# Two attention blocks and a routed feed-forward: biases split on GpSimd, keys spread first, a layer norm ahead of two maxima, and the last gathers taken tile by tile

## The chip, the cores and the metric

One core of a Trainium2 chip runs the whole program. The metric is the device time of one execution in microseconds; three runs of the kernel before were timed, and their median is what the change is compared with. TensorE does matrix products and transposes into PSUM, VectorE and ScalarE work on PSUM and SBUF, GpSimd works on SBUF only and issues indirect DMAs, and SyncE (SP) issues most of the other DMAs.

## The reference

The input x has 8 sequences of 256 tokens with 128 channels, so 2048 tokens. Two blocks follow each other.

```python
x = _layernorm(x + _L0_attn_ref(x, ...), axis=-1)   # block A: 16 query heads of 8, one key and value head, rotary, causal
x = _layernorm(x + _L0_ffn_ref(x, ...), axis=-1)    # block B, and out

# block B
h = x + _attention(_rmsnorm(x, g1), wq, wk, wv, wo)  # 16 query heads of 64, 4 key heads, rotary, causal
return h + _moe(_rmsnorm(h, g2), router_w, router_b, w1, w2, w3)

# _moe: every token takes one of 8 experts (the larger number of its two admitted choices)
logits = xf @ router_w + router_b
h = jax.nn.gelu(xf @ w2e * (xf @ w1e), approximate=False)
slot = jnp.where(tmask[..., None] > 0, y[:, None, :], xf[:, None, :])
out = jnp.einsum('tkD,tk->tD', slot, scores)
```

Both attentions add biases or scales from small vectors: block A adds bq, bk, bv to its projections and bo to its output, and the router adds router_b.

## The kernel before

A token tile is 128 tokens; there are 16, two for each sequence. The program is a software pipeline over steps from FIRST = -4 to 7. Each stage works on one sequence per step, and `AHEAD` says how many steps ahead it runs: PA (project and rotate block A), MA (its row maxima), SA (its scores and values), TA (its output, residual and layer norm), PB, MB, SB and TB the same for block B, the last with routing. All engines walk the steps in the same order. Transposes, projections and maxima go through a ring of four PSUM banks (`RING`), filled in the order of a list that is written out by hand; the first three steps have lists of their own (`OPENING`). A bank is filled again once its reader has freed it.

**The opening.** In step -4 sequence 0 is turned, projected (`project_a`, L857) and rotated on VectorE (`rotate_a`, L1470 to L1478). GpSimd spreads the rotated values (`spread_a`, L619): queries go to `qz` as high part, high part and low part (L624, L627), keys to four strips of `kz` (L631, L632). TensorE transposes the keys (`turn_keys_a`, L895) and then the queries (`turn_queries_a`, L886); both wait on the semaphore `kz_in`, which the last instruction of the spread raises. VectorE copies the turned keys (`first_keys_a`, L1487), ScalarE the turned queries (L2085). Then `second_step` begins: TensorE waits for the inputs, the tables, the output weights and the biases, and forms twelve blocks of maxima (`form_maxima_a`, L913), each reduced by VectorE (L1428). The maxima are turned (L924), negated by ScalarE and laid as a row beside the queries by a DMA on SP (`row_of_max_a`, L544). Scores (L815) wait for that row.

The biases of all products are kept as three bfloat16 parts in `bias3`, which one product with ones adds (L872 for the projections). `split_biases` (L1626) makes them on VectorE in seven instructions, each waiting for the one before; it is the first thing in VectorE's `second_step`. In step -4 GpSimd, after its spread, clears `kdiag` and `zeros` (L709, L710); SP then fills 2 MB of DRAM with those zeros (L517).

**The fourth step** (FIRST + 3 = -1) is the first that takes the general order. VectorE's part of it reads in this order: residual of block A and its statistics, four reductions of block B's maxima (`maxima(s, 2, 6)`), the layer norm with its Newton step (`layernorm_a`, L1400 to L1531), the normed input of block B (`normed`, L1622). TensorE then turns that input (L775), ScalarE copies it as `xb_hi`, VectorE subtracts it (`split_x`, L1540) and TensorE projects (L1088).

**The end.** Expert outputs go to DRAM by slot, and GpSimd gathers them back by token tile with one indirect DMA for each (L677). VectorE adds them to the kept sums (`add_outputs`, L1930), takes statistics (`statistics`, L1937), and `variance` and `layernorm` finish with ScalarE's help. Tiles are taken in groups, `GATHERS`: 0 to 4, 5 to 9, 10 to 12, 13 to 15. The last group waits for all three of its gathers on one semaphore of `yg_last`. SP writes each finished group (L589).

## Time and profile before

| | before |
|---|---|
| median of three runs | 505.92 us |
| lowest, highest | 505.67, 510.81 us |
| profiled execution | 507.95 us |
| its span, first to last instruction | 506.1 us |
| mean granted clock of TensorE in it | 0.96 |

The profiled execution is one of its own, 2.0 us above the median; what lies around its span is 1.85 us. All rows come from it, and their times are counted from the start of the span.

### The profile page before, as it was taken

Reading aid. Unit: us, or ns where it says so; the run is one execution under the profiler, and the core shown is the slowest. Engines: PE = TensorE matmul, PEld = TensorE weight load, DVE = VectorE, ACT = ScalarE, POOL = GpSimd, SP = SyncE. Lnnn points to the kernel's source line nnn. Section 1 sums busy time; section 2 is a strip of 40 time slices with the busy share of each in tenths; the row PEclk is TensorE's granted clock in tenths of the full one; section 3 lists DMA queues with packets and bytes.
Section 4 is the critical chain, followed back from the end, with each engine's and each line's share of the span. In section 5 each row is a group of like instructions: output and inputs, shape, how many; then the busy total and the mean of one; then the engine's idle time right before and its main releaser. Section 6 shows DMA issues by size and latency. Waiting matters only on the chain.

```text
span 506.1 us, 8720 instructions
## 1 busy us (share of the span) xinstructions
PE 434.0 (86%) x3133; PEld 255.5 (50%) x3133; DVE 366.9 (72%) x1022; ACT 233.3 (46%) x440; POOL 166.1 (33%) x210
## 2 busy tenths in 40 slices
PE   3667885999999999999999999989888988889930
PEld 1433544554455645655564656546444536566620
DVE  1757688867895897788679868847985646765785
ACT  1142633385376358527643852754253331544432
POOL 6113340330242042324122431403413566061541
PEclk9979799799999999999999999999999999999985
DMA  7600000000003002100300030030071145023223
GB/s 212 215 2 1 3 2 0 3 1 1 1 4 85 2 3 52 35 2 4 85 1 4 3 84 3 3 85 1 3 219 34 41 98 172 1 84 101 73 69 99
DMA packets 19048, 23.94 MB, mean 47 GB/s; under 512 B 2454, under 2 KB 15326, under 8 KB 18110
## 3 DMA queue, kind: packets, MB, share of 16 engines
q1 hardware_dynamic: 15260, 18.27, 13.4%
q0 software_dynamic: 1648, 4.07, 2.9%
q10 hardware_dynamic: 2098, 1.05, 0.8%
q8 instruction: 26, 0.43, 0.4%
q14 instruction: 16, 0.13, 0.1%
HBM read 16.79 MB, written 6.28 MB: 46 GB/s over the span
## 4 chain that ended last, share of the span: by engine, by line
PE 58%; DVE 19%; ACT 4%; DMA 4%; issue 3%; POOL 2%; SPq 0%; POOLq 0%; DVEq 0%
PE ps_r L1063 8%; PE ps_r L1088 6%; PE ps_r L936 5%; PE ps_st L1027 5%; PE ps_st L1340 4%; PE ps_r L1076 4%; PE ps_r L831 3%; PE ps_r L913 3%; ACT pt L2049 3%; PE ps_r L767 2%; DVE rmax L1428 2%; PE ps_r L1360 2%; PE ps_r L1042 2%; DVE qbuf L1579 2%; DVE rmax_a L1428 2%
## 5 line engine op out<-in xcount | busy, mean ns | idle before, releaser
L648 POOL TENSOR_TENSOR qkr<-qkr,prod 128x512 f32<-128x512 f32 (+1 forms) x48 | 52.5, 1098 | 156.4 <-DVE prod L1567 156.2
L1428 DVE TENSOR_REDUCE rmax_a<-ps_r 128x2 f32<-128x512 f32 (+1 forms) x96 | 62.0, 684 | 23.4 <-PE ps_r L913 23.3
L1428 DVE TENSOR_REDUCE rmax<-ps_r 128x2 f32<-128x512 f32 (+1 forms) x96 | 62.3, 683 | 18.8 <-PE ps_r L1042 14.3
L2049 ACT ACTIVATE pt<-ps_st 128x1024 f32<-128x1024 f32 x48 | 46.9, 1019 | 26.9 <-PE ps_st L1027 26.9
L684 POOL TENSOR_TENSOR oT<-pvb,oT 128x1024 f32<-128x1024 f32 x14 | 32.9, 2372 | 70.6 <-DMA oT<-inv_dram 70.6
L2040 ACT ACTIVATE pt<-ps_st 128x1024 f32<-128x1024 f32 x48 | 46.6, 1024 | 14.6 <-PE ps_st L815 14.4
L1063 PE MATMUL ps_r<-pt,vb 128*64 128x512 f32 x192 | 48.2, 608 | 0.8 <-ACT pt L2049 0.5
L2131 ACT ACTIVATE pvb<-ps_r 128x512 f32<-128x512 f32 x32 | 19.0, 596 | 64.2 <-PE ps_r L1063 63.9
L1027 PE MATMUL ps_st<-qbuf,kbuf 64*128 64x512 f32 x288 | 39.8, 408 | 0.0
L913 PE MATMUL ps_r<-kq_a 128*128 128x512 f32 x84 | 35.5, 475 | 4.6 <-DVE bias L1635 3.7
L767 PE MATMUL ps_r<-cbt 128*128 128x256 bf16 (+1 forms) x96 | 30.7, 319 | 0.0
L1027 PEld LDWEIGHTS ps_st<-qbuf,kbuf 64*128 64x128 f32 x288 | 25.2, 184 | 9.6 <-issue 5.4
L1564 DVE TENSOR_TENSOR qkr<-ps_r,cft 128x512 f32<-128x512 f32 (+1 forms) x48 | 28.4, 592 | 0.9 <-PE ps_r L1088 0.9
L1042 PE MATMUL ps_r<-kbuf,qbuf 128*128 128x512 f32 x64 | 27.6, 488 | 0.0
L936 PE MATMUL ps_r<-wob,oT 128*128 128x128 f32 x224 | 27.0, 276 | 0.3 <-issue 0.3
L831 PE MATMUL ps_r<-pt,va 128*32 128x512 f32 x192 | 24.8, 619 | 2.8 <-DVE kbuf L1584 2.1
L913 PEld LDWEIGHTS ps_r<-kq_a 128*128 128x128 f32 x84 | 16.2, 204 | 21.7 <-issue 11.5
L936 PEld LDWEIGHTS ps_r<-wob,oT 128*128 128x128 f32 x224 | 26.2, 192 | 1.1 <-issue 1.0
L1098 PE MATMUL ps_r<-cft,qkr 128*128 128x128 f32 x160 | 24.4, 293 | 2.3 <-DVE prod L1567 1.2
L1579 DVE TENSOR_TENSOR qbuf<-ps_r,qbuf 128x512 fp32r<-128x512 f32 x32 | 20.7, 685 | 6.3 <-ACT qbuf L2149 6.3
L657 POOL DMA_INDIRECT xs_dram<-x_all,sidx x14 | 13.9, 990 | 29.7 <-DVE sidx L1870 14.7
L677 POOL DMA_INDIRECT pt<-ys_dram,gidx x16 | 15.2, 952 | 23.1 <-DMA ys_dram<-qkr 16.1
(257 smaller groups left out, 903.0 us busy)
## 6 DMA issues: line engine op xcount, KB each, us to landing
oT<-inv_dram SPq DMA_DIRECT2D x14, 512.0 KB, 5.7
xs_dram<-pvb SPq DMA_DIRECT2D x1, 2048.0 KB
pt<-in_L_ffn_w SPq DMA_DIRECT2D x2, 1024.0 KB, 7.7
ys_dram<-qkr SPq DMA_DIRECT2D x14, 128.0 KB, 1.8
qkr<-xs_dram POOLq DMA_DIRECT2D x4, 256.0 KB, 6.4
x_all<-in_L_attn_x ACTq DMA_DIRECT2D x1, 896.0 KB, 6.2
pvb<-xs_dram POOLq DMA_DIRECT2D x3, 256.0 KB, 4.5
out<-x_all SPq DMA_DIRECT2D x1, 640.0 KB, 3.9
```

Of the source, the lines that this page charges most:

```text
L648: nc.gpsimd.tensor_tensor(part, part, prod[:, (3 * t + i) % 2, 0:w], ALU.add).then_inc(add_in, 1)
L684: ins = nc.gpsimd.tensor_tensor(oT[:, k], pvb[(s - 1) % 2][:, k, :, :].rearrange("p t (g c) -> p t g c", g=G), oT[:, k], ALU.mult)
L767: nc.tensor.matmul(o[:, :, P * (i >= 4):], ident_b, qmask.unsqueeze(1).broadcast_to([P, heads, P]), start=True, stop=False, skip_group_che ...
L831: mm = nc.tensor.matmul(o[RG * a:RG * (a + 1), :], va[n % 2][:, kt, :], pt_a(kind)[:, 4 * a:4 * a + 4, :], start=i == 0, stop=i == len(blo ...
L913: nc.tensor.matmul(o, q, k, start=True, stop=True).then_inc(full, 1)
L936: mm = nc.tensor.matmul(o[:, 0:C], of, wob[:, j, :], start=j == 0, stop=j == H // 2 - 1)
L1027: mm = nc.tensor.matmul(o[2 * half + b], k, q, start=False, stop=ql, tile_position=(DB * b, 0))
L1042: mm = nc.tensor.matmul(o, qhi[1 - u][:, i - 4, P:], kdiag[1 - u][:, i % 2, :, :], start=False, stop=True, skip_group_check=True)
L1063: mm = nc.tensor.matmul(o[DB * b:DB * (b + 1), :], vb[s % 2][:, kt, hk, :], pt_b(kind)[:, G * hk:G * (hk + 1), :], start=j == 0, stop=j == ...
L1428: nc.vector.tensor_reduce(heads_of(i), ps_r[:, b, :].rearrange("p (h k) -> p h k", h=4 if i < 4 else 2), AX.X, ALU.max).then_inc(free[b], 1)
L2040: nc.scalar.activation(pt_a(kind)[:, 8 * half:8 * half + 8, :], ps_st[:, c % 2, :, :].rearrange("p b (h t) -> p (b h) t", h=4), ACT.Exp, s ...
L2049: nc.scalar.activation(pt_b(kind)[:, 8 * half:8 * half + 8, :], ps_st[:, c % 2, :, :].rearrange("p b (h t) -> p (b h) t", h=4), ACT.Exp, s ...
```

## The change

Four edits, all of order or of the engine that does the work; no arithmetic changes.

- `split_biases` moves from VectorE, where it was first in the second step, to GpSimd, at the end of the first step behind the memsets. TensorE's wait for it moves from the head of its second step to just ahead of the projection that uses the biases.
- For sequences 0 and 1 `spread_a` writes the keys' strips first and raises a new semaphore, `keys_in`, on which the keys' transposes wait; the queries follow and raise `kz_in`.
- In the fourth step VectorE reduces two of block B's maxima ahead of the layer norm and two behind it, where it reduced all four ahead.
- The last three gathers raise a semaphore each. VectorE takes sums and statistics of tiles 13 and 14, then those of tile 15.

```diff
@@ spread_a
+                def spread_keys(done):
+                    for i in (0, 2):
+                        nc.gpsimd.tensor_copy(places[:, :, :, DA * i:DA * (i + 1)], hi_k)
+                    nc.gpsimd.tensor_tensor(places[:, :, :, DA:2 * DA], one, hi_k, ALU.subtract).then_inc(done, 1)
+
+                if n < 2:
+                    spread_keys(keys_in)
                 nc.gpsimd.tensor_tensor(qz[:, :, :, 2 * DA:3 * DA], both[:, :, 0:H, :], high[:, :, 0:H, :],
                                         ALU.subtract)
                 for i in range(2):
-                    nc.gpsimd.tensor_copy(qz[:, :, :, DA * i:DA * (i + 1)], high[:, :, 0:H, :])
...
+                    ins = nc.gpsimd.tensor_copy(qz[:, :, :, DA * i:DA * (i + 1)], high[:, :, 0:H, :])
+                if n < 2:
+                    ins.then_inc(kz_in, 1)
+                else:
+                    spread_keys(kz_in)
+
+            def split_biases():
+
+                pool.wait_ge(first_bias, 48)
+                pool.wait_ge(late_bias, 32)
+                nc.gpsimd.tensor_copy(bias3[:, :], bias[:, :]).then_inc(bias_in, 1)
+                pool.wait_ge(bias_in, 2)
+                for k, rows in enumerate((slice(RG, 2 * RG), slice(2 * RG, P), slice(2 * RG, P))):
+                    nc.gpsimd.tensor_tensor(bias[rows, :], bias[rows, :], bias3[rows, :], ALU.subtract).then_inc(bias_in, 1)
+                    pool.wait_ge(bias_in, 2 * k + 3)
+                    nc.gpsimd.tensor_copy(bias3[rows, :], bias[rows, :]).then_inc(bias_in, 1)
+                    pool.wait_ge(bias_in, 2 * k + 4)
@@ GpSimd, first step
                     nc.gpsimd.memset(zeros, 0.0).then_inc(zx_in, 1)
+                    split_biases()
@@ GpSimd, end
-            for part in range(2):
-                for k in range(*GATHERS[2 + part]):
-                    gather(k, 1, yg_last[part])
+            for k in range(*GATHERS[2]):
+                gather(k, 1, yg_three)
+            for i, k in enumerate(range(*GATHERS[3])):
+                gather(k, 1, yg_final[i])
@@ TensorE, turn_keys_a
-                pe.wait_ge(kz_in, s + AHEAD["PA"] + 1)
+                if s < FIRST + 2:
+                    pe.wait_ge(keys_in, s + AHEAD["PA"] + 1)
+                else:
+                    pe.wait_ge(kz_in, s + AHEAD["PA"] + 1)
@@ TensorE, second_step
-                pe.wait_ge(bias_in, BIAS_OPS)
                 form_maxima_a(s, 0, 8)
                 turn_maxima_a(s, 0)
                 turn_input_a(s)
                 form_maxima_a(s, 8, 12)
+                pe.wait_ge(bias_in, BIAS_OPS)
                 project_a(s)
@@ VectorE, second_step
-                split_biases()
                 maxima_a(s, 0, 12)
@@ VectorE, step
-                maxima(s, 2, 6)
+                early = s == FIRST + 3
+                maxima(s, 2, 4 if early else 6)
                 own_maxima_a(s, 4, 6)
                 if "TA" in on:
                     layernorm_a(s)
                 if "PB" in on:
                     normed(n, x1_all[:, NT * n:NT * (n + 1), :])
+                if early:
+                    maxima(s, 4, 6)
                 own_maxima_a(s, 6, 7)
@@ VectorE, end
+            def last_outputs(first, end):
+
+                lo = GATHERS[3][0]
+                for k in range(first, end):
+                    dve.wait_ge(yg_final[k - lo], 16)
+                    ins = V.scalar_tensor_tensor(z_all[:, k, :], yg[1][:, k - PASSES[1][0], :], wy[:, k:k + 1],
+                                                 z_all[:, k, :], ALU.mult, ALU.add)
+                link(ins)
+                for k in range(first, end):
+                    ins = V.bn_stats(fstat[:, k, :], z_all[:, k, :])
+                link(ins)
...
-            add_outputs(3)
-            statistics(3)
+            last_outputs(13, 15)
+            last_outputs(15, 16)
             variance(2)
             layernorm(2)
```

## Rows read from the trace of the kernel before

**Rows 1.** The page: busy time of the engines, and TensorE's clock in 40 slices.
```profile
PE 434.0 (86%) x3133; PEld 255.5 (50%) x3133; DVE 366.9 (72%) x1022; ACT 233.3 (46%) x440; POOL 166.1 (33%) x210
...
PEclk9979799799999999999999999999999999999985
```

**Rows 2.** Timeline, GpSimd: start, us, line op, count, idle before and its releaser.
```profile
10.72 0.72 POOL L624 TENSOR_TENSOR flat<-qkr_a,hr 128x256 f32<-128x256 f32 x1 [1.95 <-DVE hr L1478]
11.38 0.73 POOL L627 COPY flat<-hr 128x256 f32<-128x256 f32 x2
12.06 0.41 POOL L631 COPY kz<-hr 128x64 f32<-128x64 f32 x2
12.44 0.32 POOL L632 TENSOR_TENSOR kz<-qkr_a,hr 128x64 f32<-128x64 f32 x1
...
14.47 0.53 POOL L710 MEMSET pvb<- 128x512 f32 x1
```

**Rows 3.** Timeline, TensorE, 12 to 28 us.
```profile
12.81 0.90 PE L895 MATMUL ps_r<-cft,kz 128*128 128x128 f32 x3 [3.95 <-POOL kz L632]
13.50 1.91 PE L886 MATMUL ps_r<-cft,flat 128*128 128x128 f32 x8
19.13 3.91 PE L913 MATMUL ps_r<-kq_a 128*128 128x512 f32 x8 [3.71 <-DVE bias L1635]
...
25.73 0.30 PE L872 MATMUL ps_r<-bias,ones 128*128 128x288 bf16 x1
...
27.70 0.43 PE L797 MATMUL ps_st<-cbt 32*32 32x512 bf16 x16
```

**Rows 4.** Timeline, ScalarE, the last copy of turned queries.
```profile
15.45 0.60 ACT L2085 ACTIVATE kq_a<-ps_r 128x512 fp32r<-128x512 f32 x1 [0.26 <-PE ps_r L886]
```

**Rows 5.** Stretches: length, busy PE, PEld, DVE, ACT, POOL, clock, DMA share, GB/s.
```profile
15.00:16.00 1.00, 0.42 (x2) 0.02 (x1) 0.99 (x2) 0.74 (x2) 0.00 (x0) 1.00 0.00 0
...
22.00:23.00 1.00, 1.00 (x3) 0.41 (x2) 1.00 (x3) 0.00 (x0) 0.00 (x0) 1.00 0.10 35
```

**Rows 6.** Timeline, SP: its two DMAs of the row of maxima.
```profile
23.74 4.90 SPq L544 DMA_DIRECT2D kq_a<-nega  x2
```

**Rows 7.** DMA view, opening: issuer, count, KB, us from issue to landing.
```profile
wob<-in_L_ffn_wo SPq DMA_DIRECT2D x1, 512.0 KB, 6.3
```

**Rows 8.** Timeline, VectorE, fourth step.
```profile
83.52 2.45 DVE L1428 TENSOR_REDUCE rmax<-ps_r 128x4 f32<-128x512 f32 x4
85.89 0.15 DVE L1400 TENSOR_TENSOR root_a_a<-root_a_r 128x4 f32<-128x4 f32 x1
...
89.38 0.42 DVE L1540 TENSOR_TENSOR xb_lo<-ps_r,xb_hi 128x256 fp32r<-128x256 f32 x1 [1.20 <-ACT xb_hi L2112]
```

**Rows 9.** Timeline, TensorE: the normed input turned, third and fourth step.
```profile
55.92 0.44 PE L775 MATMUL ps_r<-cft,xn 128*128 128x128 f32 x2 [1.81 <-DVE xn L1622]
...
88.24 0.69 PE L775 MATMUL ps_r<-cft,xn 128*128 128x128 f32 x2 [4.05 <-DVE xn L1622]
```

**Rows 10.** Timeline, ScalarE, fourth step: the root's last instruction.
```profile
84.39 0.21 ACT L2071 ACTIVATE root_a_r<-root_a_ln 128x4 f32<-128x4 f32 x1
```

**Rows 11.** Timeline, GpSimd: the gather of the tile before the last.
```profile
494.07 0.94 POOL L677 DMA_INDIRECT pt<-ys_dram,gidx  x1 [0.30 <-issue]
```

**Rows 12.** DMA view at 494.0 to 494.2 us, the same gather.
```profile
pt<-ys_dram,gidx POOLq DMA_INDIRECT x1, 3.8
```

**Rows 13.** Timeline, VectorE, end.
```profile
497.64 0.60 DVE L1960 TENSOR_SCALAR x_all<-x_all,kz 128x128 f32<-128x128 f32 x2
499.43 0.88 DVE L1930 SCALAR_TENSOR_TENSOR x_all<-pt,kz,x_all 128x128 f32<-128x128 f32 x3 [1.19 <-DMA pt<-ys_dram,gidx]
500.34 0.68 DVE L1937 BATCH_NORM_STATS2 kz<-x_all 128x6 f32<-128x128 f32 x3
```

**Rows 14.** The chain that ended last: start, us, what.
```profile
90.24 2.56 PE ps_r L1088 x6
...
96.99 1.66 PE ps_r L1088 x6
```

More of the change, by code:

```diff
@@ L407, in build @@
         yg_even_odd = [sem("yg_even"), sem("yg_odd")]
-        yg_last = [sem("yg_last0"), sem("yg_last1")]
+        yg_three = sem("yg_three")
+        yg_final = [sem("yg_final0"), sem("yg_final1"), sem("yg_final2")]
         fin_in, fin_act = sem("fin_in"), sem("fin_act")
@@ L433, in build @@
         kz_in = sem("kz_in")
+        keys_in = sem("keys_in")
         blocks_zero = sem("blocks_zero")
@@ L623, in spread_a @@
                 high = hr[:, :, :].bitcast(F32).rearrange("p t (h d) -> p t h d", d=DA)
+                places = kz[:, :, 0:P].rearrange("p t (a r) -> p t a r", a=4)
+                one, hi_k = (x[:, :, H:, :].broadcast_to([P, NT, 4, DA]) for x in (both, high))
+                def spread_keys(done):
[4 more added lines that the diff above has]
+                    spread_keys(keys_in)
                 nc.gpsimd.tensor_tensor(qz[:, :, :, 2 * DA:3 * DA], both[:, :, 0:H, :], high[:, :, 0:H, :],
@@ L626, in spread_a @@
                 for i in range(2):
-                    nc.gpsimd.tensor_copy(qz[:, :, :, DA * i:DA * (i + 1)], high[:, :, 0:H, :])
-                places = kz[:, :, 0:P].rearrange("p t (a r) -> p t a r", a=4)
-                one, hi_k = (x[:, :, H:, :].broadcast_to([P, NT, 4, DA]) for x in (both, high))
-                for i in (0, 2):
-                    nc.gpsimd.tensor_copy(places[:, :, :, DA * i:DA * (i + 1)], hi_k)
-                nc.gpsimd.tensor_tensor(places[:, :, :, DA:2 * DA], one, hi_k, ALU.subtract).then_inc(kz_in, 1)
+                    ins = nc.gpsimd.tensor_copy(qz[:, :, :, DA * i:DA * (i + 1)], high[:, :, 0:H, :])
[13 more added lines that the diff above has]
+                    pool.wait_ge(bias_in, 2 * k + 4)
             def split_weights():
@@ L1624, in normed @@
                 ins.then_inc(xn_in, 1)
-            def split_biases():
-                dve.wait_ge(first_bias, 48)
-                dve.wait_ge(late_bias, 32)
-                nc.vector.tensor_copy(bias3[:, :], bias[:, :]).then_inc(bias_in, 1)
-                dve.wait_ge(bias_in, 2)
-                for k, rows in enumerate((slice(RG, 2 * RG), slice(2 * RG, P), slice(2 * RG, P))):
-                    nc.vector.tensor_tensor(bias[rows, :], bias[rows, :], bias3[rows, :], ALU.subtract).then_inc(bias_in, 1)
-                    dve.wait_ge(bias_in, 2 * k + 3)
-                    nc.vector.tensor_copy(bias3[rows, :], bias[rows, :]).then_inc(bias_in, 1)
-                    dve.wait_ge(bias_in, 2 * k + 4)
             def second_step(s):
-                split_biases()
                 maxima_a(s, 0, 12)
@@ L1927, in add_outputs @@
                 else:
-                    dve.wait_ge(yg_last[part - 2], 16 * (hi - lo))
+                    dve.wait_ge(yg_three, 16 * (hi - lo))
                 for k in range(lo, hi):
```

## The prediction

> **What bounds the kernel now.** I read the page first, then the timelines of the three stretches that the change touches, engine by engine, then the DMA view and the chain. Over the span TensorE is busy 86%, VectorE 72% [rows 1], but that average belongs to the long middle, which the change does not touch. The edits lie in the first 30 us, around 84 us and in the last 6 us, and what ends the waits there has to be read from those stretches.
>
> The opening is one chain through four engines: rotate on VectorE, spread on GpSimd, transposes on TensorE, copies, then maxima on TensorE and VectorE in turn. GpSimd spreads the queries first and the keys last [rows 2], and TensorE's first three transposes wait for the end of it, at 12.81 [rows 3]. The last of what the maxima need is ScalarE's copy ending at 16.05 [rows 4]. Yet the maxima start at 19.13, and their row names as releaser the split of the biases on VectorE [rows 3]. So for 3 us TensorE waits for biases that its next product needs only at 25.73 [rows 3]. That is the largest idle that the change goes at.
>
> Around 84 us VectorE reduces four maxima in a row before it comes to the layer norm [rows 8], and TensorE stands idle 4.05 us for the normed input [rows 9]. At the end the last three gathers are awaited as one; VectorE is idle 1.19 us until 499.43, then adds three tiles and takes three tiles' statistics [rows 13].
>
> **Opening, keys first.** The queries' part on GpSimd takes from 10.72 to 12.06, the keys' part from 12.06 to 12.44 + 0.32 = 12.76 [rows 2]. With the keys first they are done 0.70 after 10.72, at 11.42, and the three transposes go at about 11.47. The total is unchanged, so the queries are ready at 12.74, where eight transposes can start at about 12.79 instead of 13.50 [rows 3], since the three no longer stand ahead of them. Gain 0.71: ScalarE's last copy ends at 16.05 - 0.71 = 15.34 [rows 4]. VectorE's copy of the keys moves 1.34 ahead with its transposes (12.81 to 11.47) and so is not the last. The new increment hangs on an instruction that was there already and costs nothing; GpSimd's memsets keep their time, so the 2 MB zero fill issued behind them does too. For the second spread I take no gain of its own: the maxima of that step also wait for the queries, whose time on GpSimd stays.
>
> **Opening, biases on GpSimd.** With VectorE free, TensorE's wait ends with that copy: 15.34 and 0.2 for the four waits in a row ahead of the product (one takes 0.05, from 12.76 to 12.81 [rows 2, 3]) gives 15.54 instead of 19.13, a gain of 3.59 for both edits. The same wait holds three others (inputs, tables, output weights). Those are in: between 15 and 16 no DMA moved a byte [rows 5]. From there the chain is reductions, paced by VectorE, rotate, spread, transposes and so on, each released by the one before; it moves as a whole.
>
> What covers the split: GpSimd starts it at 14.47 + 0.53 = 15.00 [rows 2]. Four casts and three subtractions of 280 elements; from its copies of 256 (0.73 for two) and its subtraction of 256 (0.72) [rows 2] I take 4 x 0.40 + 3 x 0.79 = 3.97, and 0.1 for each of six own waits: done at about 19.6. Lower bound: all seven at a copy's 0.37, 2.6; upper: twice the 4.6, which ends at 24.2. The product that needs them is due at 25.73 - 3.59 = 22.14, so 2.5 are to spare; at the upper bound 2.1 are lost. Behind the split on GpSimd stands only the second spread, not due before 25.5, and the splitting of weights after it.
>
> What moves into new company: the first row of maxima goes from ScalarE by a DMA on SP, issued at 23.74 [rows 6], after the fill of zeros had ended: DMA traffic was down to 35 GB/s between 22 and 23 [rows 5]. Now it is issued at 20.15, inside the fill. The scores that read it are due at 27.70 - 3.59 = 24.11 [rows 3]. The fill still moved a little between 22 and 23, so data right behind it lands between 22 and 24, which is early enough; the slowest load of the opening under traffic took 6.3 [rows 7], which from 20.15 is 26.45, or 2.3 too late. I take nothing, for the fill's end is the nearer row. The Trainium skill, "DMA: Bandwidth & Descriptors", section "Queues, rings and completion order", says that a transfer's completion signal lands only after every earlier write of the same DMA engine, whichever queue it came from; it speaks for a landing after the fill and never at 20.15 plus a small transfer's time. No row here shows a small transfer behind the fill; by the rule the sum stays if the fill's own writes are through by 24.1, and loses up to the same 2.3 if not.
>
> **Fourth step.** The four reductions run 83.52 to 85.97, a pitch of 0.61, and the layer norm follows at 85.89 [rows 8]; ScalarE's roots were ready at 84.60 [rows 10], and two reductions end about 84.8. With two of them moved behind it, it starts 2 x 0.61 = 1.22 earlier, and so does TensorE at 88.24 [rows 9]. The two reductions then lie in VectorE's idle 1.20 before 89.38, where it waits for ScalarE's copy [rows 8]: cover 1.20 for 1.22. They hold two PSUM banks longer; the first matmul to want one comes after the transposes and two others, by when they are reduced. Gain 1.22, between 0 (if they delay the split of x) and 1.22.
>
> **End.** The tile before the last was issued at 494.07 and landed 3.8 later, at 497.87; VectorE is then at the layer norm that starts at 497.64 and takes 0.60 [rows 11 to 13]. From 498.25 two sums and two statistics take two thirds of 0.88 + 0.68 [rows 13] and two links: until about 499.35, just inside the wait for the last tile at 499.43. After that one third is left, 0.52, with about 0.16 for the pipeline of single instructions and the links: 0.68 in place of 1.63. Gain 0.95; nothing at all if the tiles land together. The end chain behind it is unchanged.
>
> **Sum.** 3.59 + 1.22 + 0.95 = 5.76. The profiled execution took 507.95 around a span of 506.1, so a like one should take 502.2. The runs' median is 505.92, 2.0 below it; the edits remove waits that both have, so I take the same off: 505.92 - 5.76 = 500.2.
>
> **Rivals.**
> - *TensorE's clock changes its pattern.* The page shows dips to the lower level in the third, fifth and eighth of its 40 slices of 12.65 us [rows 1]. The one at 88 us makes six products take 2.56 on the chain; at the higher level six take 1.66 [rows 14]. From 88.24 to the products' end at 92.80 TensorE has 4.56 us of such work [rows 9, 14], which would shrink by 35%, 1.6. For: the idle before it falls from 4.05 to 2.8. Against: in the fifth slice the clock dips where TensorE waited only 1.81 [rows 1, 9]. Gone: 498.6. One such dip more elsewhere: 501.8. The Trainium skill, "TensorE: Matmul & The Clock Gate", section "Why this matters for your kernels", advises against idle gaps between bursts since they bring the lower rate. By that rule the shorter idle favours 498.6; the dip after 1.81 speaks against it.
> - *The row of maxima lands late* behind the zero fill: up to 2.3, so 502.5.
> - *The last gathers land together,* because the output's 640 KB runs beside them: 0.95 lost, 501.1. That the end edit does nothing is this case.
> - *The two moved reductions are in the way* of the split of x: 1.2 lost, 501.4.
> - *GpSimd's split is late* (at the upper bound 2.1 lost, 502.3). This is also the case on the other side: the kernel gets slower when the split ends after 22.14 + 5.76 = 27.9, which is 12.9 us for seven instructions, 1.8 each, where rows show 0.37 and 0.72 [rows 2].
>
> **Chances.** Forecast 0.56 (own range 499.3 to 501.0, from half of the smallest gains lost to a microsecond more); dip gone 0.12; dip more 0.07; late row 0.06; gathers together 0.06; reductions in the way 0.06; GpSimd late 0.04, and so late that it is slower 0.03. The range is 498.3, the lost dip less the 0.25 between the two nearest runs, to 502.5, the late row; it leaves out less than 0.1. About 1% is what a measurement of this kernel can tell from no change: faster by over 1% is below 500.86. That holds for nine tenths of the forecast and the lost dip, 0.63; slower only the last case, 0.03; the rest 0.34.
>
> **What would show it.** In the changed profile the first maxima at about 15.5 and released by ScalarE's copy; GpSimd's seven instructions from 15.0 to 19.6, with no wait of the projection on them; scores not waiting for a DMA at 24.1; TensorE's idle before the normed input 2.8 us, and none on VectorE before the split of x; a single sum and statistic after the last gather. It is wrong if the maxima start later than 16, if a wait on GpSimd or a DMA takes the place of the biases, or if an idle further down swallows the shift.

## The result and the profile after

| | before | after |
|---|---|---|
| median | 508.82 us (20 runs) | 504.80 us (20 runs) |
| lowest, highest | 505.67, 514.38 us | 501.06, 508.53 us |
| profiled execution | 507.95 us | 507.54 us |
| its span, mean granted clock | 506.1 us, 0.96 | 505.7 us, 0.956 |

The ratio is 0.9929 [0.9905, 0.9954]: faster by 0.7%, which is no change by the 1% bound. 500.2 was predicted, 498.3 to 502.5. The forecast is missed by 4.6 us, and the result lies outside its range. Ratios here and below leave out runs over 1.5% above the fastest of their kernel, among them one of 575.41 us of the kernel before and one of 1028.38 us of `old_end_late`; intervals are for 95%.

Two things stand out at once. The kernel before, over 20 runs, has a median 2.9 us above the three that were shown (505.92). And the two profiled spans differ by only 0.4 us, though the opening and the fourth step have each left their mark. That comparison flatters the kernel before: its profiled execution lies 0.9 us below its median, that of the changed kernel 2.7 us above its own. Page of the changed kernel, busy time and granted clock, to [rows 1]:

```profile
PE 438.5 (87%) x3133; PEld 257.8 (51%) x3133; DVE 367.3 (73%) x1015; ACT 233.4 (46%) x440; POOL 170.4 (34%) x217
...
PEclk9989898999999999999999999999878999899985
```

TensorE is busy 4.5 us longer for as many instructions, and the clock line has dips in slices 29 to 31 and 35, which [rows 1] does not have.

**Opening.** Timeline of the changed kernel, GpSimd, to [rows 2]:

```profile
11.16 0.32 POOL L632 TENSOR_TENSOR kz<-qkr_a,hr 128x64 f32<-128x64 f32 x1
...
12.11 0.74 POOL L639 COPY flat<-hr 128x256 f32<-128x256 f32 x2
...
15.04 0.42 POOL L649 CAST bias<-qkr 128x280 bf16<-128x280 f32 x1
15.54 0.70 POOL L652 TENSOR_TENSOR qkr<-qkr,bias 32x280 f32<-32x280 f32 x1
...
18.84 0.41 POOL L654 CAST bias<-qkr 64x280 bf16<-64x280 f32 x1
```

TensorE, to [rows 3], then ScalarE's last copy, to [rows 4], and the DMA of the row of maxima on SP, to [rows 6]:

```profile
11.53 0.90 PE L923 MATMUL ps_r<-cft,kz 128*128 128x128 f32 x3 [2.67 <-POOL kz L632]
12.90 1.97 PE L911 MATMUL ps_r<-cft,flat 128*128 128x128 f32 x8 [0.46 <-POOL flat L639]
15.86 4.14 PE L941 MATMUL ps_r<-kq_a 128*128 128x512 f32 x8 [0.99 <-ACT kq_a L2115]
...
22.41 0.30 PE L897 MATMUL ps_r<-bias,ones 128*128 128x288 bf16 x1
...
24.37 0.43 PE L822 MATMUL ps_st<-cbt 32*32 32x512 bf16 x16
```
```profile
14.90 0.60 ACT L2115 ACTIVATE kq_a<-ps_r 128x512 fp32r<-128x512 f32 x1 [0.26 <-PE ps_r L911]
```
```profile
20.55 4.77 SPq L546 DMA_DIRECT2D kq_a<-nega  x2
```

The keys are ready first, the maxima start at 15.86 and not at 19.13, released by ScalarE, and the split ends at 18.84 + 0.41 = 19.25, 3.2 us before the product that wants it. The gain is 3.27.

**Fourth step.** VectorE and then TensorE, to [rows 8] and [rows 9]:

```profile
78.70 1.26 DVE L1456 TENSOR_REDUCE rmax<-ps_r 128x4 f32<-128x512 f32 x2
79.87 0.15 DVE L1428 TENSOR_TENSOR root_a_a<-root_a_r 128x4 f32<-128x4 f32 x1
...
82.09 1.28 DVE L1456 TENSOR_REDUCE rmax<-ps_r 128x2 f32<-128x512 f32 x2
83.36 0.42 DVE L1568 TENSOR_TENSOR xb_lo<-ps_r,xb_hi 128x256 fp32r<-128x256 f32 x1
```
```profile
82.22 0.69 PE L800 MATMUL ps_r<-cft,xn 128*128 128x128 f32 x2 [2.86 <-DVE xn L1650]
```

Two reductions precede the layer norm, two follow the normed input, VectorE no longer waits before the split of x, and TensorE's idle is 2.86 instead of 4.05: 1.19 gained.

**Where it went.** The step's marker on VectorE (a memset of `carrier` in each residual) dates the kernel's progress. Its last instance, and the gather of the tile before the last, which is 494.07 in [rows 11]; first before, then after:

```profile
341.68 0.06 DVE L1517 MEMSET carrier<- 128x1 f32 x1
```
```profile
335.19 0.06 DVE L1545 MEMSET carrier<- 128x1 f32 x1
...
494.00 0.95 POOL L700 DMA_INDIRECT pt<-ys_dram,gidx  x1 [0.30 <-issue]
```

At its last marker the changed kernel is 6.5 us ahead, more than the edits give, and at 494 it is level. Between the two lie the routing steps and the experts, which no edit touches. Stretches, columns as in [rows 5] (the third number from the end is the granted clock), before:

```profile
45.00:100.00 55.00, 42.08 (x249) 25.93 (x247) 44.54 (x121) 20.50 (x44) 17.92 (x19) 0.84 0.01 1
...
360.00:372.00 12.00, 10.37 (x83) 6.27 (x75) 11.40 (x29) 5.47 (x12) 4.94 (x6) 1.00 0.41 129
372.00:380.00 8.00, 6.12 (x44) 2.89 (x46) 6.36 (x20) 3.06 (x6) 0.00 (x0) 1.00 0.63 167
380.00:444.00 64.00, 55.61 (x416) 32.65 (x414) 38.92 (x135) 23.06 (x39) 28.17 (x32) 1.00 0.24 67
```

and after:

```profile
45.00:100.00 55.00, 42.30 (x294) 26.14 (x282) 46.54 (x128) 26.69 (x55) 19.95 (x19) 0.94 0.01 2
...
360.00:372.00 12.00, 11.37 (x70) 6.87 (x69) 8.79 (x23) 5.35 (x10) 2.13 (x4) 0.72 0.67 216
372.00:380.00 8.00, 6.17 (x40) 3.08 (x38) 6.53 (x13) 3.83 (x6) 3.75 (x2) 0.79 0.34 73
380.00:444.00 64.00, 56.58 (x400) 34.18 (x400) 39.48 (x132) 21.01 (x37) 24.84 (x31) 0.95 0.21 62
```

The same two groups of matmuls there, before and then after:

```profile
370.33 1.66 PE L1027 MATMUL ps_st<-qbuf,kbuf 64*128 64x512 f32 x12
...
391.35 3.82 PE L936 MATMUL ps_r<-wob,oT 128*128 128x128 f32 x32
```
```profile
364.81 2.93 PE L1055 MATMUL ps_st<-qbuf,kbuf 64*128 64x512 f32 x12
...
388.79 5.45 PE L964 MATMUL ps_r<-wob,oT 128*128 128x128 f32 x32
```

In its profiled execution the kernel before ran these stretches at 2.4 GHz and had its low clock at 45 to 100 us (0.84). The changed one had the better clock early (0.94), which can account for the 2.0 us by which 6.5 exceeds 3.27 + 1.19. It fell to 1.2 GHz for parts of 360 to 444, and there it lost its lead. This is one execution of each kernel; what repeats over runs is in the experiments.

**End.** VectorE, to [rows 13], and the last gather in the DMA view, to [rows 12]:

```profile
498.10 0.35 DVE L1963 SCALAR_TENSOR_TENSOR x_all<-pt,kz,x_all 128x128 f32<-128x128 f32 x1
499.06 0.35 DVE L1963 SCALAR_TENSOR_TENSOR x_all<-pt,kz,x_all 128x128 f32<-128x128 f32 x1 [0.61 <-DMA pt<-ys_dram,gidx]
499.44 0.49 DVE L1967 BATCH_NORM_STATS2 kz<-x_all 128x6 f32<-128x128 f32 x2
499.97 0.35 DVE L1963 SCALAR_TENSOR_TENSOR x_all<-pt,kz,x_all 128x128 f32<-128x128 f32 x1
500.36 0.29 DVE L1967 BATCH_NORM_STATS2 kz<-x_all 128x6 f32<-128x128 f32 x1
```
```profile
pt<-ys_dram,gidx POOLq DMA_INDIRECT x1, 4.4
```

The single sum and statistic behind the last gather are there, but the tile before it landed at 499.0 instead of 497.87, 5.0 after its issue, so the pair's work ends at 499.93 (499.44 + 0.49) and not at 499.35.

### The profile page after: what moved, and what is told of

Same layout as the page of the kernel before. It is cut to its first block, busy times and chain, and to the rows that moved or that the text cites. A ratio compares the mean times of both kernels' runs of the same rounds, so it can differ in the third digit from the quotient of the medians.

```text
span 505.7 us, 8720 instructions
## 1 busy us (share of the span) xinstructions
PE 438.5 (87%) x3133; PEld 257.8 (51%) x3133; DVE 367.3 (73%) x1015; ACT 233.4 (46%) x440; POOL 170.4 (34%) x217
## 4 chain that ended last, share of the span: by engine, by line
PE 61%; DVE 18%; DMA 4%; ACT 4%; issue 3%; POOL 2%; SPq 0%; POOLq 0%; DVEq 0%
PE ps_r L1091 8%; PE ps_r L1116 6%; PE ps_st L1055 6%; PE ps_r L964 5%; PE ps_st L1368 5%; PE ps_r L1104 4%; PE ps_r L856 3%; PE ps_r L941 3%; PE ps_r L792 3%; ACT pt L2079 2%; PE ps_r L1388 2%; PE ps_r L1070 2%; DVE rmax L1456 2%; DVE qbuf L1607 2%; DVE rmax_a L1456 2%
## 5 line engine op out<-in xcount | busy, mean ns | idle before, releaser
L1055 PE MATMUL ps_st<-qbuf,kbuf 64*128 64x512 f32 x288 | 42.3, 428 | 0.0
L1055 PEld LDWEIGHTS ps_st<-qbuf,kbuf 64*128 64x128 f32 x288 | 26.7, 196 | 10.4 <-issue 5.8
L964 PE MATMUL ps_r<-wob,oT 128*128 128x128 f32 x224 | 28.7, 286 | 0.3 <-issue 0.3
L964 PEld LDWEIGHTS ps_r<-wob,oT 128*128 128x128 f32 x224 | 27.8, 202 | 1.0 <-issue 0.8
```

The costliest lines, as they stand in the source:

```text
L964: mm = nc.tensor.matmul(o[:, 0:C], of, wob[:, j, :], start=j == 0, stop=j == H // 2 - 1)
L1055: mm = nc.tensor.matmul(o[2 * half + b], k, q, start=False, stop=ql, tile_position=(DB * b, 0))
```

## The experiments

Each series was timed beside the kernel before, whose median was 508.28, 510.01, 508.70 and 508.33 us in the four. In the second it was 1.3 to 1.7 us above the other three, so that series' ratios come out low; between kernels of different series the times say as much as the ratios. Where only parts of the change are made, the diff ahead of the prediction holds the lines, and only the sign of a part is shown here.

### First series: the change again, and its parts

```diff
again:        all of the change
bias_only:    + split_biases() on GpSimd, bias_in awaited at project_a; nothing else
fourth_only:  + early = s == FIRST + 3 and the two maxima behind normed(); nothing else
end_only:     + yg_three, yg_final, last_outputs(); nothing else
```

> The changed kernel once more, beside fresh runs of the kernel before. Theory A (the edits give what they remove; what differs is where TensorE's clock falls, anew in each run): VectorE's statistics of the second sequence's block A about 6 us earlier than in the first trace and the mean clock of the runs the same for both kernels; time 4 to 6 us below before. Theory B (the kernel pays the gain back by more time at the low clock from the routing steps on): mean clock of the changed kernel's runs lower than that of before by 0.004 or more, and the time 3 us or less below.

> Only the split of the biases goes to GpSimd, and the wait for it to the projection; keys stay last. Theory A: first maxima at 16.2, released by VectorE's or ScalarE's copy, 2.9 us earlier than before, and the time 2.5 to 3 us below before. Theory B: the same start, but half of it or less in the time. If the split on GpSimd were in the way, the projection would wait for it beyond 22.8.

> Only the layer norm of the fourth step goes ahead of two maxima. Theory A: TensorE's idle before the normed input 2.8 us in place of 4.05, no idle of VectorE ahead of the split of x, 1.2 us less by the fifth step, up to 1 us more if the dip of the clock behind it gets shorter; time 1 to 2 us below. Theory B: no time at all.

> Only the last three gathers by tile. Theory A in its form of the prediction: tile 14 lands before 498.3 and variance starts 0.95 us earlier after the last gather's issue (4.8 us in place of 5.74). Rival: tiles 14 and 15 land nearly together beside the output's write, and from the issue to the variance it takes 5.3 to 5.5 us, a gain of 0.3; time within 0.5 us of before.

| kernel | median us (runs) | ratio to before | span and clock of its trace |
|---|---|---|---|
| again | 505.04 (12) | 0.9936 [0.9902, 0.9969] | 504.9, 0.949 |
| bias_only | 504.43 (12) | 0.9939 [0.9912, 0.9966] | 502.4, 0.964 |
| fourth_only | 507.68 (12) | 1.0018 [0.9985, 1.0052] | 503.8, 0.968 |
| end_only | 507.15 (12) | 0.9990 [0.9958, 1.0022] | 505.8, 0.964 |

The change again gives the same gain within its interval, 3 to 4 us. Its last marker comes 3.9 us earlier than before, not 6, and the mean clock of its runs is 0.957 against 0.959, so neither theory of that run came as stated. The biases alone give as much as the whole change (0.9939 and 0.9936). With them the first maxima start 2.69 us earlier (predicted 2.88):

```profile
16.44 4.13 PE L926 MATMUL ps_r<-kq_a 128*128 128x512 f32 x8 [1.02 <-ACT kq_a L2085]
```

The fourth step's edit shows the 1.2 us at its place in its trace and nothing over the runs, its theory B. The end's edit alone shows no gain over the runs that can be told from none. In its trace the last gather to the aggregate takes 4.7 us, which is theory A's 4.8, but the output's write was issued early there, 2.3 ahead of the last gather, and the last two gathers landed 4.0 and 3.5 after their issue.

### Second series: the fourth step once more, the end's write, the clock

```diff
fourth_again: the kernel fourth_only, once more
no_fourth:    the changed kernel without the fourth step's edit
late_write:   the changed kernel, and on SP
               sp.wait_ge(fin_act, i + 1)
+              if i == 0:
+                  for landed in yg_final:
+                      sp.wait_ge(landed, 16)
warm:         the changed kernel, and on TensorE
+            def warm(o, count):
+                for _ in range(count):
+                    nc.tensor.matmul(o, ident_b, cbt[:, 0:4 * P], start=True, stop=True)
             def turn_x(s, name, x, ready, fillers):
                 o = fill(s, name)
+                warm(o, fillers)
                 pe.wait_ge(xn_in, ready)
```

Fillers are matmuls whose result nobody reads. There are 6 ahead of the input in the third step and 10 in the fourth, 6 ahead of the second turned maxima of the fourth step and 5 ahead of those of the first routing step. They write into the bank that the next transposes overwrite.

> The fourth step's edit alone, once more. Its first trace gained 1.2 us at the place, yet its runs were not faster. Theory A (the gain is real and the runs merely scatter with TensorE's clock): TensorE's idle before the normed input 2.86 again, and the time 1 to 1.5 us below before, so that both sets together come out 0.5 to 1 below. Theory B (it is given back further down, by the clock or by a bank held longer): the same idle, time equal to before or above it again.

> The changed kernel with only the fourth step's edit undone, so all four maxima ahead of the layer norm again. Theory A: idle of TensorE 4.05 again, next step's statistics 1.2 to 1.7 us later, time 1.2 us above the changed kernel (about 506). Theory B: time equal to the changed kernel's or below (504.8 or less).

> The changed kernel, but the write of the first ten output tiles (640 KB) waits until the last three gathers have landed. Theory C (that write is what holds the gathers of tiles 14 and 15 back to 4 to 5 us, and makes them land together): each gather lands 2.7 us after its issue as the earlier ones do, tile 15 at 2.7 to 3.0, and from the last gather's issue to its variance it takes 4.3 us in place of 5.8 to 6.1; time 1 to 1.5 us below the changed kernel, if the late write still ends ahead of the last one. Rival: the gathers are slow by themselves, and nothing moves, or the last write now queues behind 640 KB and costs 1 us or more.

> The changed kernel with TensorE kept busy by products that nobody reads (into the bank that it is about to fill) in four of its idle gaps: 6 before the normed input of the third step, 6 before the last row of maxima of that step, 10 before the normed input of the fourth, 5 before the turned maxima of the routing step. They change no result. Theory A (the spread of the times is where the clock falls after such gaps): fewer falls to the low level between 50 and 100 us, mean clock up by 0.005 or more, time 1 to 2 us below the changed kernel. Rival: the clock falls as before, and the time stays or rises by the fillers' own 0.2 us each where they overshoot.

| kernel | median us (runs) | ratio to before | span and clock of its trace |
|---|---|---|---|
| fourth_again | 509.72 (12) | 0.9976 [0.9941, 1.0011] | 507.9, 0.961 |
| no_fourth | 504.23 (6) | 0.9892 [0.9855, 0.9929] | 501.1, 0.968 |
| late_write | 503.00 (6) | 0.9880 [0.9830, 0.9929] | 500.6, 0.959 |
| warm | 504.21 (6) | 0.9862 [0.9824, 0.9899] | 503.0, 0.968 |

The fourth step's edit alone shows nothing over the runs once more. Without it the changed kernel is not slower than with it: a mean of 504.65 us against 504.80 over the 44 runs of the changed kernel, where theory A of that run expected 506. With the write held back, the last two gathers, which took 3.0 to 5.3 us in the other traces, land 2.7 to 3.0 us after their issue (DMA view, held-back write, all three, their median):

```profile
pt<-ys_dram,gidx POOLq DMA_INDIRECT x3, 2.7
```

The last gather to the aggregate of the statistics takes 4.8 us there, more than the 4.3 of its theory C. `warm` has a mean of 503.68 us, 1.1 below the changed kernel, and a mean clock of 0.967 against its 0.957, as its theory A had it. TensorE in the fourth step of `warm`, with the ten fillers ahead of the input and an idle of 0.48 in place of 2.86:

```profile
80.42 2.33 PE L799 MATMUL ps_r<-cbt 128*128 128x512 bf16 x10
83.23 0.44 PE L808 MATMUL ps_r<-cft,xn 128*128 128x128 f32 x2 [0.48 <-DVE xn L1660]
```

### Third series: the keys alone, the end's edit with its gathers unhindered, both remedies

```diff
keys_only:    + keys spread first, keys_in; nothing else
old_end_late: as late_write, with the end of the kernel before (one wait for three gathers)
best:         warm and late_write together, and 6 fillers ahead of the first group of slots
again2:       all of the change
```

> Only the keys' spread is moved ahead of the queries' on GpSimd in the first two steps; the biases stay on VectorE, the fourth step and the end stay as before. Theory A (the two opening edits add up, as in the prediction's steps): the three transposes of the keys start at 11.5 instead of 12.81, those of the queries at 12.9, ScalarE's last copy ends at 15.5 instead of 16.05, but VectorE still splits the biases after its copies, so the first maxima start only as far earlier as that split moves: about 0.6 us (the whole opening gained 3.27 and the biases alone 2.69, which leaves 0.58), at 18.5. Theory B (keys first gives nothing while the biases are still VectorE's, because VectorE's own order, not the queries, sets when the split begins): first maxima at 19.1 and the same time as before. Over the runs either is under the 1% that a measurement tells: 0.6 or 0 us off a median of 508 to 509; the trace decides.

> Opening and fourth step as changed, the end's last three tiles awaited as one as before, and the output's 640 KB write is held back on SP until these three gathers have landed. Its partner is the changed kernel with the same held-back write (503.0 us, 9.89 us from the last gather's issue to the end of the span, each gather landing 2.7 after its issue). Theory A (with the gathers landing at 2.7, one tile after the other, the end edit is worth what the prediction said, most of 0.95): here the last gather to the end takes 10.5 to 10.8. Theory B (VectorE's own chain of sums and layer norms is late by then, so that all tiles have landed before it comes to them, and waiting for one or three is the same): 9.9 to 10.1 here too, and the end edit is worth 0.2 at most even with its gathers unhindered.

> The changed kernel with the output's 640 KB write held back until the last three gathers have landed, and with matmuls of no use to the result put ahead of TensorE's waits in the third and fourth step, at the maxima's transposes of the routing step and ahead of the first group of slots (6 more there). Theory A (the two effects are apart: unhindered gathers give 0.5 to 0.7 at the end, the filled waits 0.8 to 1.5 by keeping TensorE at its higher level more of the time): 1.5 to 2 us below the changed kernel of the same session, a ratio to the kernel before of 0.983 to 0.987, mean granted clock 0.965 to 0.97. Theory B (where the clock falls is chance, and filling four places only moves it): no more than 0.7 below the changed kernel, and its mean clock at 0.958 as the others.

> The changed kernel once more, as comparator beside the other three. Theory A (its gain over many runs is 3.6 to 4.0 us, as in the two series so far, 0.9929 and 0.9936; the 5.76 of the prediction was too much by the opening's 0.3, the end's 0.65 and something not yet placed): ratio 0.992 to 0.994, and its own time within 1% of 505. Theory B (the kernel's true gain is what its opening and fourth step show at their place, 3.3 + 1.4 + 0.3 = 5.0, and the two series fell short by chance of TensorE's clock): ratio 0.990. In either case the first maxima start at 15.9 and the carrier of the last step before the routing comes 4 to 6.5 us earlier than before, by where the clock fell.

| kernel | median us (runs) | ratio to before | span and clock of its trace |
|---|---|---|---|
| keys_only | 508.15 (10) | 0.9994 [0.9956, 1.0033] | 506.5, 0.965 |
| old_end_late | 504.23 (10) | 0.9930 [0.9892, 0.9969] | 501.3, 0.968 |
| best | 501.37 (6) | 0.9851 [0.9807, 0.9895] | 499.5, 0.976 |
| again2 | 503.89 (12) | 0.9921 [0.9882, 0.9960] | 506.6, 0.944 |

The keys alone move the maxima to 18.00, where the biases still release them. That is 1.13 earlier, and twice what was expected, since VectorE's copy of the keys and with it the split of the biases come earlier too:

```profile
18.00 2.47 PE L926 MATMUL ps_r<-kq_a 128*128 128x512 f32 x5 [3.14 <-DVE bias L1648]
```

So the two opening edits are not a sum of separate parts: at this place the keys are worth 1.13 alone and 0.58 on top of the biases. Over the runs the keys alone are level with the kernel before.

With unhindered gathers the end's edit is worth less than nothing in the trace. VectorE with the write held back, tile by tile (first) and all three at once (second):

```profile
493.66 0.61 DVE L1966 SCALAR_TENSOR_TENSOR x_all<-pt,kz,x_all 128x128 f32<-128x128 f32 x2
494.30 0.49 DVE L1970 BATCH_NORM_STATS2 kz<-x_all 128x6 f32<-128x128 f32 x2
494.82 0.35 DVE L1966 SCALAR_TENSOR_TENSOR x_all<-pt,kz,x_all 128x128 f32<-128x128 f32 x1
495.21 0.29 DVE L1970 BATCH_NORM_STATS2 kz<-x_all 128x6 f32<-128x128 f32 x1
495.54 0.32 DVE L1977 BATCH_NORM_AGGREGATE kz<-kz 128x2 f32<-128x6 f32 x3
```
```profile
494.58 0.87 DVE L1948 SCALAR_TENSOR_TENSOR x_all<-pt,kz,x_all 128x128 f32<-128x128 f32 x3
495.49 0.68 DVE L1955 BATCH_NORM_STATS2 kz<-x_all 128x6 f32<-128x128 f32 x3
496.21 0.31 DVE L1962 BATCH_NORM_AGGREGATE kz<-kz 128x2 f32<-128x6 f32 x3
```

No DMA wait stands on either: the tiles are in when VectorE comes. From the first sum to the aggregate it takes 1.88 by tile and 1.63 at once, so the split costs 0.25 there. From the last gather to the end of the span it is 9.9 by tile and 9.6 at once. Theory B of that run holds in its mechanism; its 9.9 to 10.1 was too long.

`best` is 2.5 us below the changed kernel of its series by the medians, more than the 1.5 to 2 of its theory A, and its runs have a mean clock of 0.974; the next series times it again. `again2` has the ratio of its theory A.

### Fourth series: a square with less scatter

```diff
best_both:     best, once more
best_opening:  best without the fourth step's edit, with 15 fillers for 10 there
best_fourth:   best without the two opening edits
best_neither:  best without either, with 15 fillers for 10 there
```

> The fastest kernel so far again (501.37 before): the whole change with the filled waits of TensorE and the held-back write. It is the corner of the square that has both the opening and the fourth step. Theory A (gains at their place are kept to the end): 4.4 to 4.7 us below the corner that has neither, that is 3.3 from the opening and 1.2 to 1.4 from the fourth step. Theory B (the fourth step's gain is given back further down): 3.3 below that corner, and level with the corner that has the opening alone.

> As the one above without the fourth step's edit (fifteen filler matmuls ahead of the fourth step's input in place of ten, for its longer wait). Theory A: 1.2 to 1.4 us slower than the corner with both. Theory B: the same time, within 0.3. In its trace the layer norm comes 1.2 us later after the carrier's sum in either case, and VectorE waits 1.2 for ScalarE's copy before the split of x again.

> As the first without the opening's two edits: biases split on VectorE, keys spread last. First maxima at 19.1 again. Theory A: 3.3 us slower than the corner with both, and 1.2 to 1.4 faster than the corner with neither. Theory B for the fourth step: level with the corner with neither.

> The filled waits, the held-back write and the end by token tile alone, with the opening and the fourth step as in the kernel before. Theory A (the filled waits and the held-back write are worth the same 2.5 to 3.5 us here as on top of the change): about 506, a ratio to the kernel before of 0.994 to 0.996. Theory B (most of what was put down to the change is the clock's, and the filled waits give it all): under 503, within 1.5 us of the corner with both.

The two opening edits are on or off, and so is the fourth step's edit: four kernels, the corners of the square.

| kernel | median us (runs) | ratio to before | mean us, all runs | mean clock |
|---|---|---|---|---|
| best_both | 503.32 (6) | 0.9881 [0.9840, 0.9921] | 502.48 | 0.9697 |
| best_opening | 502.82 (12) | 0.9886 [0.9860, 0.9912] | 503.26 | 0.9702 |
| best_fourth | 505.67 (12) | 0.9931 [0.9905, 0.9956] | 505.79 | 0.9676 |
| best_neither | 504.47 (6) | 0.9922 [0.9895, 0.9949] | 504.52 | 0.9752 |

A straight fit over these 36 runs gives the opening 2.3 ± 1.4 us and the fourth step -0.2 ± 1.4 (a loss as soon as a gain; ± is the 95% interval). With the run's granted clock as a third term it gives the opening 2.7 ± 0.6 and the fourth step 1.0 ± 0.6, and 0.30 us for each 0.001 of clock; what is left then scatters by 0.8 us instead of 2.1. So at like clock (the clock held equal by the fit), in this square, both gains show at the end, and a term for having both adds 0.1 ± 1.2. Such a fit takes the clock as something that the edits leave alone, which is not shown. The fourth step's part does not repeat: a fit of the same kind over the 218 runs outside the square gives it 0.0 ± 0.6. Over the runs as they come it is not shown here either: the corner with it alone is above the corner with neither, against theory A, and has the lower clock, 0.9676 to 0.9752, worth 2.3 us by the same 0.30. In the four traces the time from this step's marker to the next is 33.47 with the edit and 34.49 without, again 1.0.

By the means the corner with both is 2.0 us below the one with neither, less than either of its theories (4.4 to 4.7, and 3.3), and 3.3 below the corner without the opening, as that run's theory A had it. The corner with neither lies between its two theories, at 504.5 where one had 506 and the other under 503: filled waits, held-back write and end edit by themselves stand at 0.9922, about 4 us under the kernel before. The fastest kernel repeats less well than its first series said (503.32 after 501.37): its 12 runs have a mean of 501.8.

## Why the prediction was wrong, step by step

**The base.** The step "I take the same off: 505.92 - 5.76" failed. The three runs, 505.67, 505.92 and 510.81, were taken for the kernel's median. Over 103 runs of the four series (all but the one of 575.41) the kernel before has a mean of 509.0 and a standard deviation of 2.2 us. Two of the three were at its fast end, and the profiled execution at 507.95, which the text called 2.0 above the median, was below it. The range was built on the 0.25 between the two nearest runs; the third, 4.9 above them, did not enter it. Starting from 508.8, the same sum gives 503.1, 1.7 from the result. This is 2.9 of the 4.6.

**The sum.** 5.76 was forecast. The three times that the changed kernel was run, 43 runs beside 76 of the kernel before, compared within each series over the runs that the ratios take, give 3.6 ± 0.8 us. At like clock it is 4.3 ± 0.6: where clocks were recorded for both (80 of these runs), the changed kernel's mean is 0.958 and that of the kernel before 0.961, at 0.24 us for each 0.001. By its terms:

- *Keys and biases, 3.59:* right in mechanism, 3.27 in size, in every trace with both edits (15.85 to 15.89). The transposes of the queries began at 12.90 for 12.79, and ScalarE's copy ended at 15.50 for 15.34: 0.16. The four waits ahead of the product took 0.36 for 0.2, another 0.16. The split was done at 19.25 for 19.6, its subtractions 0.70 for 0.79. This gain is also there over the runs: 0.9939 with the biases alone, and in the square 2.3 ± 1.4 us as the runs come and 2.7 ± 0.6 at like clock.
- *The row of maxima, nothing:* right. Issued at 20.55 inside the fill of zeros (369 GB/s between 20 and 21), and the scores at 24.37 waited for no DMA. The fill was all but through by 23 (stretch of the changed kernel, columns as in [rows 5]):

```profile
22.00:23.00 1.00, 1.00 (x8) 0.70 (x6) 1.00 (x3) 0.00 (x0) 0.00 (x0) 1.00 0.05 16
```

  By the rule of the Trainium skill, "DMA: Bandwidth & Descriptors", section "Queues, rings and completion order", the row's completion signal lands only behind the fill's earlier writes on the same DMA engines. The trace agrees as far as that the landing was in time; it shows no landing time for this DMA.
- *Fourth step, 1.22:* right at its place, and not shown at the end. It is 1.19 there, and 1.2 in each of the seven traces without fillers that have the edit against the five that have not. From that step's marker to the next it is 1.5 on average (0.8 in `fourth_only`). But none of the comparisons over runs shows it. A fit over the 242 runs of the four series that the ratios take, with a term for each edit alone, for the two opening edits together, for the fillers, the held-back write and the series, gives it 0.0 ± 0.6 us, and with the clock as a further term 0.4 ± 0.4. So the step that failed is to carry a wait removed at 84 us to the end of the kernel as it stands ("the edits remove waits that both have"). The traces show where it can go. From the last marker to the gather of the tile before the last the eleven traces with the edit take 155.3 us on average (152.0 to 158.8), the seven without it 153.1 (151.6 to 155.5), and over all eighteen this time is longer where the clock at 340 to 484 us is lower (correlation -0.86).
- *End, 0.95:* wrong in the trace. The step that failed is "from 498.25 two sums and two statistics ... until about 499.35, just inside the wait for the last tile": it took the landing of the tile before the last, 497.87, as fixed. That was 3.8 from its issue; it took 5.0 after, and 5.3 in both repeats. Over eleven traces without the held-back write the time from the last gather to the aggregate is 5.54 for three at once (five traces, 5.2 to 5.7) and 5.39 by tile (six, 4.7 to 5.7): 0.14, less than their scatter. The rival "the last gathers land together" is what happened in four of the six by tile (within 0.2 to 0.8 us), and the cause it named, the 640 KB beside them, is shown by holding these back: 2.7 to 3.3 us for each. What the edit is worth hangs on when that write is issued. Issued 1.0 to 1.2 us behind the gather of the tile before the last, in `no_fourth` and `warm`, it leaves that gather at 3.0 and 3.1 and delays only the last one, to 4.6. There the pair's work is done inside the wait, and the aggregate starts 0.78 behind the last landing, where three at once need 1.6. VectorE in `no_fourth`:

```profile
495.29 0.35 DVE L1960 SCALAR_TENSOR_TENSOR x_all<-pt,kz,x_all 128x128 f32<-128x128 f32 x1 [0.55 <-DMA pt<-ys_dram,gidx]
495.68 0.29 DVE L1964 BATCH_NORM_STATS2 kz<-x_all 128x6 f32<-128x128 f32 x1
496.00 0.31 DVE L1971 BATCH_NORM_AGGREGATE kz<-kz 128x2 f32<-128x6 f32 x3
```

  Over the runs the fit gives the end's edit more than the traces do, 1.0 ± 0.8, and 0.6 ± 0.5 with the clock; no trace places that. By the rule of the same section of the Trainium skill, a completion comes only behind earlier writes of its DMA engine, so small gathers would wait for pieces of the large write. The runs agree with that, though a shared bandwidth would show the same, and in the kernel before a gather issued 0.5 ahead of the write (494.07 and 494.57) took 3.8 as well.

The opening's 3.27, the fourth step's 1.0 to 1.2 and the end's 0.14 make 4.4 to 4.6, near the 4.3 ± 0.6 at like clock, and the 3.6 that came out is 0.7 less, by the clock's 0.003. That the two meet proves nothing: an opening of 3.27, a fourth step of nothing and an end of 0.14 make 3.4, which is the 3.6 ± 0.8 as it came. Of the 1.7 us that the forecast gain was too large, 0.3 are placed in the opening; the rest lies between the fourth step and the end, and the runs do not divide it.

**The clock.** The rivals had it as one dip gone or one more, 1.6 us each way. Dips gone and dips more both came, in one trace, and the price was larger: early in the changed kernel about 2 us gained beyond the edits, and 6.4 lost between the last marker and the gather. Over the runs the times follow the clock (correlation -0.83 to -0.94 in the three series of the changed kernel). No term of the prediction held a spread like this: the 44 runs of this one kernel reach from 499.6 to 508.5, twice as wide as the range.

What stays open is whether a shorter wait in the fourth step shifts slow stretches to the routing steps. The traces look like it, but there are at most three of a kernel. Mean granted clock in them, by TensorE's idle before the normed input of the fourth step:

| idle there | traces | 45 to 100 us | 340 to 484 us |
|---|---|---|---|
| 4.05 | 5 | 0.87 (0.84 to 0.91) | 1.00 (0.99 to 1.00) |
| 2.86 | 7 | 0.92 (0.88 to 0.94) | 0.97 (0.94 to 1.00) |
| 0.5 to 0.6, filled | 6 | 0.98 (0.97 to 1.00) | 0.98 (0.96 to 1.00) |

Split by the edit alone, the clock at 340 to 484 us is 0.97 on average in the eleven traces with it and 0.99 in the seven without. The runs give only the mean clock of the whole, and there the evidence is thin: kernels with the edit and no fillers have 0.9580 over 83 runs, parts of the change without it 0.9612 over 40, but the kernel before, also without, 0.9589 over 103. So the shift is a reading, not shown. In the early stretch the clock rises row by row as the idle shrinks. The Trainium skill, "TensorE: Matmul & The Clock Gate", section "Why this matters for your kernels", advises against idle gaps between bursts of matmuls, since they bring the lower rate; the early stretch agrees with it (0.87, 0.92, 0.98), while the later one goes the other way (1.00, 0.97, 0.98), far from the fourth step.

## What to carry to other kernels

Take the base of a forecast from enough runs to see their spread, and write the spread into the range: here a standard deviation of 2.2 us stood beside a gain of 4. A wait that holds back work which does not need it is the safest gain in a profile (moving one wait behind twelve blocks of maxima, and its work to an idle engine, gave 2.7 us at its place and, alone, as much over the runs as all four edits); a gain that rests on when a small DMA lands is only as good as the traffic beside it, so look at what else is on the DMA engines first. And where an edit shows at its place but not at the end, compare the granted clock of the stretches behind it as well as looking for a lost dependency, and do not count its gain until runs show it.

## What was not expected

- In a single execution the clock outweighs the edits: the same 12 matmuls took 1.66 or 2.93 us, and from the last marker to the gather of the tile before the last it was 152.4 us before and 158.8 after, though no edit lies between.
- Matmuls of no use to the result, in waits of 1 to 4 us, made the kernel faster, by 1.7 ± 1.1 us in the fit over 242 runs, with a mean clock of 0.967 against 0.957. With the held-back write as well the mean is 501.8 us over 12 runs, against 504.1 over 6 with that write alone.
- The last two gathers took 3.0 to 5.3 us beside a write of 640 KB and 2.7 to 3.3 without it. To issue that write 2.8 us after the last gather instead of 0.1 to 2.5 us before it shortened the end: from the last gather to the end of the span it is 9.6 to 9.9 us in seven traces, against 10.5 on average in eleven others, more than any regrouping of the sums gave.
